# Two fp32 cross-attentions whose queries and keys stand on row tiles of the tensor engine, in place of bf16 terms stacked along the contraction

## Chip, cores and metric

The kernel runs on the 8 cores of one Trainium2 chip. Core b works on batch b alone, with no exchange between cores. The metric is the device time in microseconds (us) of the slowest core.

## What is computed

Each of 8 batches has 112 tokens `x` and 375 context tokens, both 256 wide; attention has 16 heads of 16 dimensions. Four blocks follow one another, and each needs the whole `x` of the one ahead of it. Cut to what matters:

```python
def mha(q, k, v):                       # 16 heads, d = 16, over the last axis
    scores = einsum('bqhd,bkhd->bhqk', q, k) / sqrt(16)
    return einsum('bhqk,bkhd->bqhd', softmax(scores), v)
# 0: cross-attention, both sides normalized and modulated by silu(cond)
x = x + mha(ada_ln(x) @ Wq + bq, *split(ada_ln(ctx) @ Wkv + bkv)) @ Wp + bp
# 1: self-attention with modulation and a gate
x = x + (mha(*split(modulated_ln(x) @ qkv_w + qkv_b)) @ self_o_w + self_o_b) * gate_msa
# 2: cross-attention on the raw context
x = x + mha(ln(x) @ q_w + q_b, *split(ctx @ kv_w + kv_b)) @ cross_o_w + cross_o_b
# 3: MLP with a hidden width of 1024
x = x + (gelu(modulated_ln(x) @ mlp_w1 + mlp_b1) @ mlp_w2 + mlp_b2) * gate_mlp
```

## The kernel before

Each engine has a program of its own, written out by hand, and semaphores join them; there is no scheduler, so what stands in a row in a program is what the engine does in a row. The blocks are called 0 (cross), 1 (self), 2 (cross) and the MLP. All data stays in SBUF; the weights arrive by some 20 large DMAs that SyncE issues at the start.

**A cross-attention** (a = 0 or 2) works on four groups g of four heads. For each group:

- `scores` (L382) makes the scores of two heads at a time, 112 queries by 375 keys, in PSUM banks 0 to 3, and `maximum` on VectorE (L979) takes minus the maximum of each query in two heads. A call for a pair two further on waits until the maxima of that pair of banks are taken.
- The maxima go back to the tensor engine as an operand: GpSimd splits them into two bf16 parts (L1155, L1157), `minus_maxima` (L392) transposes these, and ScalarE (L763) copies them below the queries, where they are two more rows of the contraction.
- `scores_t` (L403) makes the transposed scores, keys by queries, for a third t of the keys and the four heads of the group. With the two added rows they come out less their maximum, and ScalarE turns them into exponentials (`exponential`, L771). Banks 4 and 5 alternate.
- `values` (L415) multiplies four heads by the values, each head on its own column tile (32 columns) of the array, into bank 6, over the three thirds. A column of ones among the values gives the softmax's denominators.
- `pv_out` (ScalarE, L790) copies the result, and `divided` (VectorE, L1023 to L1030) transposes, divides and transposes back; `output` (L429) is the projection, `residual` (L1035) adds it to `x`.

**fp32 by bf16 terms.** Scores need fp32's precision. Keys and queries are each split into three bf16 parts (high, middle, low), and six products of parts stand one below the other in a contraction of 6 x 16 = 96 rows (`TERMS_K`, `TERMS_Q`), so that one bf16 pass per head does it. The price stands ahead of it. The parts of keys 0 are made by ScalarE (`key_high`, L734) and VectorE (L950 to L959) and those of keys 2 by ScalarE and GpSimd (L1170 to L1178). DMAs put the key parts in place (`stack_keys` on SyncE's queue, L1245, and `stack_middle_keys` on ScalarE's, L801: 24 of 94 KB). The query parts are made by ScalarE and VectorE (L743, L964 to L973), and a selecting matmul puts them in place (`stack`, L368: 12 bf16 matmuls a group), followed by a copy (`stacked_queries`, L750).

**Self-attention** has no such terms. It multiplies in fp32, on row tiles: head pair i stands on rows 32i to 32i+31, its even head in the first 16 rows and its odd head in the other 16 (`self_scores` L455, `self_scores_t` L465). In the profile one fp32 `matmul` call is two MATMUL records, each with a weight load of its own.

`keep_warm` (L304) issues bf16 matmuls into an idle bank, for nothing but activity. What orders the work around the change is thus the order in `tensor_program`, `cross_attention` of each engine, and the waits (`wait_ge`) in them.

## Time and profile before

| | us |
|---|---|
| median of 3 runs | 107.94 |
| lowest and highest of them | 107.62, 116.89 |
| the profiled execution | 107.37 |
| its span on core 4, the slowest, from the first to the last instruction | 105.5 |
| spans of the other cores | 103.1 to 104.0 |
| what lies outside the span | 1.87 |

The profile has the execution of core 4. Its page gives each engine's busy time, the chain of waits that ended last, and groups of instructions by line; the views used below are the groups by line and shape, the timeline (instructions in order of time, neighbours of one line merged into one row) and a table of stretches. PE is the tensor engine, PEld its weight loads, DVE VectorE, ACT ScalarE, POOL GpSimd and SP SyncE. A MATMUL record lasts until its result is out, so that records overlap: the distance between starts says what one costs in a stream, and its duration says when its reader may go.

### The profile page before, as it was taken

The page shows a single profiled execution, that of the slowest core. Times are in us where ns is not written, and L with a number is a line of the kernel's source. Part 1 is how long each engine was busy: PE and PEld are TensorE (multiplying, and loading weights), DVE is VectorE, ACT ScalarE, POOL GpSimd, SP SyncE. Part 2 cuts the span into 40 slices and gives each one's busy share as a digit, 9 for nine tenths or more (in the row PEclk, how much of TensorE's full clock was granted, in tenths as well). Part 3 has the DMA queues.
Part 4 walks back from the last instruction along what each step waited for, and adds up shares of the span by engine and source line. Part 5 has one row for each costly group of instructions (what it writes and reads, how often), then busy time and mean ns, then how long its engine had stood idle before and what let it go on. Part 6 is the DMA issues. An engine that isn't in the chain of part 4 may idle for free.

```text
span 105.5 us, 2917 instructions; the slowest of 8 cores (103.1 to 105.5 us)
## 1 busy us (share of the span) xinstructions
PE 90.3 (86%) x948; PEld 64.7 (61%) x948; DVE 53.7 (51%) x163; ACT 45.3 (43%) x98; POOL 27.8 (26%) x66
## 2 busy tenths in 40 slices
PE   0779689928979989997998999998899999799990
PEld 0679546717645646646867466696565656489960
DVE  1587798408577735342551444353977845531001
ACT  5752253412557863353234111324567887004420
POOL 6904000000204100028478500409854100020000
DMA  1779997799999894040001550000000000000001
GB/s 15 172 184 306 326 324 229 181 226 350 339 354 301 309 342 149 0 104 9 6 3 34 145 148 1 6 0 0 0 6 0 3 6 0 0 9 0 0 0 43
DMA packets 6398, 12.21 MB, mean 116 GB/s; under 512 B 850, under 2 KB 4210, under 8 KB 6127
## 3 DMA queue, kind: packets, MB, share of 16 engines
q1 hardware_dynamic: 5808, 11.65, 36.3%
q10 hardware_dynamic: 576, 0.38, 1.5%
q8 instruction: 8, 0.13, 0.5%
q14 instruction: 6, 0.05, 0.1%
HBM read 9.56 MB, written 0.11 MB: 92 GB/s over the span
## 4 chain that ended last, share of the span: by engine, by line
PE 60%; DMA 14%; DVE 9%; issue 6%; ACT 3%; SPq 2%; ACTq 1%; POOLq 1%; DVEq 1%; POOL 1%
DMA mod_w<-in_mod_w 9%; PE banks L415 7%; PE banks L403 6%; PE banks L382 5%; DMA k_stack<-k_parts 5%; PE banks L344 4%; PE banks L687 4%; PE banks L304 3%; PE banks L693 3%; PE banks L339 3%; PE banks L429 3%; DVE minus_max L979 3%; PE banks L357 2%; PE banks L482 2%; PE banks L489 2%
## 5 line engine op out<-in xcount | busy, mean ns | idle before, releaser
L979 DVE TENSOR_REDUCE minus_max<-banks 112x2 f32<-112x750 f32 x16 | 14.4, 935 | 10.4 <-PE banks L382 10.3
L771 ACT ACTIVATE prob<-banks 125x448 f32<-125x448 f32 x24 | 12.7, 544 | 6.1 <-PE banks L403 4.9
L304 PE MATMUL banks<-ident_bf 128*128 128x128 bf16 x172 | 13.0, 239 | 2.4 <-POOL ident L1186 2.4
L304 PEld LDWEIGHTS banks<-ident_bf 128*128 128x128 bf16 x172 | 11.9, 109 | 3.0 <-issue 2.7
L382 PE MATMUL banks<-k_stack,q_stack 96*112 96x375 bf16 x32 | 7.5, 331 | 3.5 <-DMA k_stack<-k_parts 1.9
L415 PE MATMUL banks<-prob,values 125*32 125x112 f32 x192 | 9.2, 269 | 0.3 <-issue 0.3
L1155 POOL CAST minus_max_parts<-minus_max 112x4 bf16<-112x4 f32 x8 | 2.4, 304 | 26.4 <-DVE minus_max L979 26.4
L1134 POOL TENSOR_TENSOR x_rstd<-x_veps,minus_half 112x1 f32<-112x1 f32 x4 | 2.2, 562 | 26.8 <-DVE x_veps L930 26.8
L403 PE MATMUL banks<-q_stack,k_stack 98*128 98x112 bf16 x96 | 8.4, 213 | 0.8 <-ACT q_stack L763 0.5
L750 ACT ACTIVATE q_stack<-banks 96x448 bf16<-96x448 f32 x8 | 4.3, 540 | 9.9 <-PE banks L368 7.7
L403 PEld LDWEIGHTS banks<-q_stack,k_stack 98*128 98x128 bf16 x96 | 5.5, 97 | 4.6 <-issue 4.2
L1149 POOL TENSOR_TENSOR w<-w,gate 128x256 f32<-128x256 f32 x8 | 5.6, 726 | 3.3 <-DVE parts_q L973 3.3
L382 PEld LDWEIGHTS banks<-k_stack,q_stack 96*112 96x112 bf16 x32 | 3.2, 129 | 5.2 <-issue 4.8
L892 DVE SCALAR_TENSOR_TENSOR mod_products<-mod_w,cond_silu_row 128x256 f32<-128x256 f32 x16 | 6.0, 416 | 0.5 <-DMA mod_w<-in_mod_w 0.4
L368 PEld LDWEIGHTS banks<-parts_q,select_q 128*96 128x96 bf16 x96 | 5.4, 123 | 1.3 <-issue 1.1
L368 PE MATMUL banks<-parts_q,select_q 128*96 128x112 bf16 x96 | 5.9, 213 | 0.1
L415 PEld LDWEIGHTS banks<-prob,values 125*32 125x32 f32 x192 | 4.1, 108 | 3.0 <-issue 1.4
L758 ACT ACTIVATE values<-banks 125x256 f32<-125x256 f32 (+1 forms) x7 | 2.7, 383 | 7.0 <-PE banks L344 7.0
L429 PE MATMUL banks<-wo,attn_t 128*112 128x256 f32 x16 | 4.9, 400 | 0.6 <-DVE attn_t L1030 0.6
L763 ACT ACTIVATE q_stack<-banks 2x448 bf16<-2x448 f32 x8 | 4.3, 537 | 1.6 <-PE banks L392 1.4
L339 PE MATMUL banks<-rows,ones 1*125 1x256 f32 (+1 forms) x14 | 4.8, 422 | 0.1
L687 PEld LDWEIGHTS banks<-x_t,w 128*128 128x128 f32 x32 | 4.4, 191 | 0.5 <-issue 0.2
(130 smaller groups left out, 159.4 us busy)
## 6 DMA issues: line engine op xcount, KB each, us to landing
mod_w<-in_mod_w SPq DMA_DIRECT2D x4, 512.0 KB, 10.3
w<-in_w SPq DMA_DIRECT2D x2, 1024.0 KB, 15.3
k_stack<-k_parts SPq DMA_DIRECT2D x20, 93.8 KB, 2.3
wo<-in_wo SPq DMA_DIRECT2D x3, 512.0 KB, 10.4
wkv<-in_wkv SPq DMA_DIRECT2D x2, 512.0 KB, 6.9
wqkv<-in_wq SPq DMA_DIRECT2D x1, 768.0 KB, 7.7
wq<-in_wq SPq DMA_DIRECT2D x2, 256.0 KB, 9.2
ada_gates<-in_ada_gates SPq DMA_DIRECT2D x1, 512.0 KB, 5.4
```

The source lines that it names most:

```text
L304: pe.matmul(ps[:, bank, 0:P], sh.ident_bf[:, :], sh.ident_bf[:, :], start=True, stop=True)
L339: pe.matmul(ps[0:KEYS[a], V_BANKS[a][t], 0:C], sh.ones[0:1, 0:KEYS[a]], row(sh, f"bv{a}"), start=True, stop=False)
L368: last = pe.matmul(ps[0:DEEP, STACK_BANK[what, g], j * T:(j + 1) * T], sh.sel[:, head % HC, w, :], sh.parts[what][:, m, w, :], start=w == ...
L382: last = pe.matmul(ps[0:T, SCORE + 2 * u + j, 0:L], sh.q_st[0:DEEP, h, :], sh.k_st[a][0:DEEP, h, 0:L], start=True, stop=True)
L403: last = pe.matmul(ps[:, SCORE_T + n % 2, j * T:(j + 1) * T], sh.k_st[a][:, h, t * KT:t * KT + P], sh.q_st[:, h, :], start=True, stop=True)
L415: last = pe.matmul(ps[j * E:(j + 1) * E, PV, 0:T], sh.v[a][:, t, g * GH + j, :], sh.prob[n % NPROB][0:KT, j * T:(j + 1) * T], start=t == 0 ...
L429: last = pe.matmul(ps[0:T, OUT_BANK[a], 0:C], sh.ot[:, g, 0:T], sh.wo[a][:, g, :], start=False, stop=g == NG - 1)
L687: last = pe.matmul(ps[:, HID_BANKS[m % len(HID_BANKS)], 0:T], sh.w1[:, c, m * P:(m + 1) * P], sh.xt[1][:, c, :], start=c == 0, stop=c == C ...
L771: act.activation(sh.prob[n % NPROB][0:KT, :], ps[0:KT, SCORE_T + n % 2, 0:GH * T], ACT.Exp, scale=SCALE).then_inc(sg.exp_done, 1)
L892: dve.scalar_tensor_tensor(sh.product[:, o, :], sh.mod_w[i][:, o, :], 1.0, sh.silu_row[:, :], ALU.mult, ALU.mult, accum_out=sh.mod_raw[:, ...
L979: dve.tensor_reduce(sh.nmax[:, h:h + 2], ps[0:T, SCORE + 2 * u:SCORE + 2 * u + 2, 0:L], AX_X, ALU.max, negate=True).then_inc(sg.max_done, 1)
L1149: pool.tensor_tensor(weights[:, k, :], weights[:, k, :], sh.gate[i][:, :], ALU.mult).then_inc(sg.gate_folded, 1)
```

## The change

The six-term stacks go, in both cross-attentions. Queries and keys stay fp32 and stand as in the self-attention, by pairs of heads on row tiles, and now even and odd heads are kept apart by zeroes.

- **Layout.** Tile (m, b) of `keys` and `queries` holds eight heads by 16 rows; in the tile of b = 0 the odd heads' rows of the queries are zero, in that of b = 1 the even heads' rows. `place_of` gives the place: heads of an even group (0, 2) stand on rows 0 to 63, those of an odd group (1, 3) on rows 64 to 127; head r = 2h + b of the group is on row tile 2 (group % 2) + h. The two heads of one call of `scores` or `scores_t` are thus on two different row tiles, and calls b = 0 and b = 1 of a group use the same two. `ORDER = [0, 1, 2, 3]` takes the groups in natural order.
- **Making them.** ScalarE writes each tile straight from PSUM with a mask as scale and a masked bias (`keys`, `queries`; keys 0 of m = 1 on VectorE). The key's free rows are set to one. The key weights are brought from order by dimension to order by head by two copies, on ScalarE for block 0 and on GpSimd for block 2; one small matmul and eight small VectorE instructions make masks and biases.
- **Maxima.** `maximum` writes into a zeroed tile laid out as 64 columns of a group. `minus_maxima` transposes it by two fp32 matmuls onto 64 rows, and VectorE adds it to the queries (`queries_minus_maxima`), so that a row of ones in the keys subtracts it. GpSimd's split and ScalarE's copy go.
- **Transposed scores.** A call now makes all three thirds for two heads (b fixed): 6 fp32 matmuls, head by head for the first two groups, third by third and head by head within it for the last two. An exponential covers one head (336 columns); there are 16 in an attention in place of 12 of 448.
- **Values** are taken a whole group at a time, 12 calls, and for the last group in two halves.
- Also: the 24 DMAs of key parts and the two of ones go, and the weights' DMAs behind them on SyncE's queue are issued earlier. Of the idle matmuls the 24 ahead of block 2's stacks and the two sixes within the attentions go. `gate(1)` moves from the end of block 1 to within the first scores of block 2, and the third part of values 2 moves to the end of block 1.

```diff
+ORDER = [0, 1, 2, 3]
+def place_of(group, r):
+    i, b = 2 * (group % 2) + r // 2, r % 2
+    return slice(i * E, (i + 1) * E), group // 2 * 2 + b
     def scores(a, g, b):
-        for j in range(2):
-            h = g * GH + 2 * u + j
-            last = pe.matmul(ps[0:T, SCORE + 2 * u + j, 0:L], sh.q_st[0:DEEP, h, :], sh.k_st[a][0:DEEP, h, 0:L], start=True, stop=True)
+        for h in range(2):
+            rows, tile = place_of(group, 2 * h + b)
+            last = pe.matmul(ps[0:T, SCORE + 2 * b + h, 0:L], sh.q[rows, tile, :], sh.k[a][rows, tile, :], start=True, stop=True)
     def minus_maxima(a, g):
-        for j in range(GH):
-            last = pe.matmul(ps[DEEP:AUG, NM, j * T:(j + 1) * T], sh.nparts[:, g * GH + j, :], sh.ident_bf[0:T, 0:T], start=True, stop=True)
+        rows = slice(group % 2 * 2 * E, (group % 2 + 1) * 2 * E)
+        for b in range(2):
+            last = pe.matmul(ps[rows, NM_BANK, b * T:(b + 1) * T], sh.nmax[:, group, b, :, :].rearrange("t h e -> t (h e)"), sh.ident[0:T, 0:T],
+                             start=True, stop=True)
+    def scores_t(a, g, b):
+        if i < NG:
+            for h in range(2):
+                if i:
+                    pe.wait_ge(sg.exp_done, base + 2 * SCORE_T_AGAIN[i] + h + 1)
+                for t in range(NT):
+                    last = transposed_score(a, g, b, h, t)
+                last.then_inc(sg.st_psum, 1)
+        else:
...
+            for t in range(NT):
+                for h in range(2):
+                    last = transposed_score(a, g, b, h, t)
...
     def cross_attention(a):                          # tensor engine
         for g in range(NG):
             scores_t(a, g, 0)
+            if g + 2 < NG:
+                scores(a, g + 2, 0)
...
+                values(a, g - 1, (0, 1), True, True)
             scores_t(a, g, 1)
...
+            if g + 2 < NG:
                 scores(a, g + 2, 1)
             if g + 1 < NG:
                 minus_maxima(a, g + 1)
...
+    def queries(a, m):                               # ScalarE
+        for b in range(2):
+            act.activation(sh.q[:, 2 * m + b, :], ps[:, Q_BANK[m], 0:T], ACT.Identity, scale=sh.mask[:, b:b + 1],
+                           bias=sh.qbias[:, a // 2 * CH + m, b:b + 1]).then_inc(sg.q_done, 1)
+    def queries_minus_maxima(a, g):                  # VectorE
+        dve.wait_ge(sg.nm_psum, a // 2 * NG + g + 1)
...
+        dve.tensor_tensor(sh.q_nm[rows, tiles, :], ps[rows, NM_BANK, 0:2 * T].rearrange("p (b t) -> p b t", t=T), sh.q[rows, tiles, :],
+                          ALU.add).then_inc(sg.nm_done, 1)
```

In the tensor engine's program of block 0, from the projected queries to the second pair of scores. Before (L357 projects the queries, L339 and L344 are the values, L368 the stacking, L382 the scores):

```order
L357 MATMUL banks<-x_t0,wq0 128x112 x4
L339 MATMUL banks<-rows,ones 125x256
L344 MATMUL banks<-wkv0,ctx_norm_t 125x256
L368 MATMUL banks<-parts_q0,select_q 96x112 x12
L344 MATMUL banks<-wkv0,ctx_norm_t 125x256
L368 MATMUL banks<-parts_q0,select_q 96x112 x12
L339 MATMUL banks<-rows,ones 125x256
L344 MATMUL banks<-wkv0,ctx_norm_t 125x256 x2
L382 MATMUL banks<-k_stack0,q_stack 112x375 x4
```

After, from the same projection on (L353 is `scores`, L366 `minus_maxima`, L372 `scores_t`):

```order
L341 MATMUL banks<-x_t0,wq0 128x112 x4
L353 MATMUL banks<-keys0,queries 112x375 x4
L320 MATMUL banks<-rows,ones 125x256
L353 MATMUL banks<-keys0,queries 112x375 x2
L325 MATMUL banks<-wkv0,ctx_norm_t 125x256 x2
L353 MATMUL banks<-keys0,queries 112x375 x2
L366 MATMUL banks<-ident,minus_max 64x112 x2
L320 MATMUL banks<-rows,ones 125x256
L325 MATMUL banks<-wkv0,ctx_norm_t 125x256 x2
L372 MATMUL banks<-queries_minus_max,keys0 125x112 x6
```

The stacking is gone from between, and the first scores stand right behind the projection; values that stood ahead of the scores now stand between and behind them.

In the tensor engine's program within the attention of block 0, the piece of one group's transposed scores with the values of the group ahead. Before:

```order
L403 MATMUL banks<-q_stack,k_stack0 128x112 x4
L415 MATMUL banks<-prob0,values0 32x112 x4
L403 MATMUL banks<-q_stack,k_stack0 128x112 x4
L415 MATMUL banks<-prob1,values0 32x112 x4
L403 MATMUL banks<-q_stack,k_stack0 128x112 x4
L415 MATMUL banks<-prob2,values0 32x112 x4
L382 MATMUL banks<-k_stack0,q_stack 112x375 x2
L392 MATMUL banks<-ident_bf,minus_max_parts 2x112 x4
```

After (L409 is `values`):

```order
L372 MATMUL banks<-queries_minus_max,keys0 125x112 x6
L353 MATMUL banks<-keys0,queries 112x375 x2
L409 MATMUL banks<-prob,values0 32x112 x12
L372 MATMUL banks<-queries_minus_max,keys0 125x112 x6
L353 MATMUL banks<-keys0,queries 112x375 x2
L366 MATMUL banks<-ident,minus_max 64x112 x2
L372 MATMUL banks<-queries_minus_max,keys0 125x112 x6
```

A group's values now stand in one block behind the first half of the next group's transposed scores, and there are fewer and larger pieces.

In VectorE's program of block 0, from the last instruction ahead of the attention to its fifth maximum. Before (L979 is the maximum, the rows ahead of it the low parts of keys and queries) and after (L907 writes keys, L913 is the maximum, L921 adds the maxima to the queries):

```order
L950 SCALAR_TENSOR_TENSOR k_rest0<-banks,cols,k_parts0 128x375
L955 CAST k_parts0<-k_rest0 128x375
L969 CAST parts_q0<-rest_q0 128x112
L959 TENSOR_TENSOR k_parts0<-k_rest0,k_parts0 128x375
L973 TENSOR_TENSOR parts_q0<-rest_q0,parts_q0 128x112
L979 TENSOR_REDUCE minus_max<-banks 112x2 x7
```

```order
L907 TENSOR_SCALAR keys<-banks,head_masks,key_bias 128x375 x2
L913 TENSOR_REDUCE minus_max<-banks 112x2 x3
L921 TENSOR_TENSOR queries_minus_max<-banks,queries 64x224
L913 TENSOR_REDUCE minus_max<-banks 112x2 x2
L921 TENSOR_TENSOR queries_minus_max<-banks,queries 64x224
```

Seven maxima stood in a row; now VectorE stands for the transposed maxima of a group between two of them.

## Rows read from the trace of the kernel before

**Rows 1.** stretches of core 4: engine busy us, clock granted, DMA share

```profile
17.00:28.20 11.20, 8.93 (x76) 5.89 (x76) 6.21 (x14) 3.51 (x8) 0.58 (x3) 1.00 0.89 255
28.20:41.70 13.50, 12.21 (x178) 7.47 (x177) 8.02 (x26) 8.78 (x19) 1.91 (x5) 1.00 0.90 304
68.90:76.90 8.00, 7.03 (x92) 5.69 (x91) 5.10 (x11) 3.41 (x7) 5.35 (x10) 1.00 0.00 0
76.90:89.00 12.10, 11.65 (x176) 7.31 (x176) 8.06 (x27) 9.49 (x20) 2.59 (x7) 1.00 0.01 3
```

**Rows 2.** timeline up to block 0's first maximum: start us, us, engine line op

```profile
11.51 0.66 ACT L831 ACTIVATE ctx_norm_t<-banks,mod 128x375 f32<-128x375 f32 x1 [1.97 <-DVE mod L901]
...
12.95 0.43 DVE L892 SCALAR_TENSOR_TENSOR mod_products<-mod_w,cond_silu_row 128x256 f32<-128x256 f32 x1 [0.43 <-DMA mod_w<-in_mod_w]
...
15.00 0.45 ACT L729 ACTIVATE x_t<-banks,mod 128x112 f32<-128x112 f32 x1 [0.40 <-DVE mod L901]
...
15.70 1.12 PE L357 MATMUL banks<-x_t,wq 128*128 128x112 f32 x8 [0.30 <-ACT x_t L729]
...
17.04 2.33 ACTq L801 DMA_DIRECT2D k_stack<-k_parts  x2
...
23.57 0.82 PE L382 MATMUL banks<-k_stack,q_stack 96*112 96x375 bf16 x4 [1.87 <-DMA k_stack<-k_parts]
...
24.17 3.64 DVE L979 TENSOR_REDUCE minus_max<-banks 112x2 f32<-112x750 f32 x4 [4.32 <-PE banks L382]
```

**Rows 3.** groups by line and shape, the stacking matmuls

```profile
L368 PE MATMUL banks<-parts_q,select_q 128*96 128x112 bf16 x96 | 5.9, 213 | 0.1
```

**Rows 4.** timeline, first transposed scores and three later turns, block 0

```profile
28.22 0.56 PE L403 MATMUL banks<-q_stack,k_stack 98*128 98x112 bf16 x8
...
31.14 0.36 PE L403 MATMUL banks<-q_stack,k_stack 98*128 98x112 bf16 x4
...
31.43 0.40 PE L415 MATMUL banks<-prob,values 125*32 125x112 f32 x8
...
31.76 0.37 PE L403 MATMUL banks<-q_stack,k_stack 98*128 98x112 bf16 x4
```

**Rows 5.** timeline, the end of block 0 and keys 2

```profile
40.69 0.83 PE L415 MATMUL banks<-prob,values 125*32 125x112 f32 x24
...
41.71 0.32 DVE L1023 STREAM_TRANSPOSE pv_blocks<-banks 128x128 f32<-128x128 f32 x1 [0.32 <-PE banks L415]
...
41.97 0.79 PE L334 MATMUL banks<-ctx_t,wkv 128*128 128x375 f32 x2
...
42.60 0.59 PE L429 MATMUL banks<-wo,attn_t 128*112 128x256 f32 x2
...
43.92 0.58 ACT L734 ACTIVATE k_parts<-banks,cols 128x375 bf16<-128x375 f32 x1 [2.95 <-PE banks L334]
...
44.39 0.57 ACT L738 ACTIVATE k_rest<-banks,cols 128x375 f32<-128x375 f32 x1
...
44.43 0.42 DVE L1035 TENSOR_TENSOR x_tokens<-banks,x_tokens 112x256 f32<-112x256 f32 x1 [1.38 <-PE banks L429]
```

**Rows 6.** timeline, the self-attention's transposed scores on row tiles

```profile
51.61 0.99 PE L465 MATMUL banks<-self_q,self_k 16*112 16x112 f32 x32
```

**Rows 7.** timeline, values of block 0: a contraction of 1 row, then of 128

```profile
27.06 0.69 PE L339 MATMUL banks<-rows,ones 1*125 1x256 f32 x2
...
27.69 0.70 PE L344 MATMUL banks<-wkv,ctx_norm_t 128*125 128x256 f32 x2
```

**Rows 8.** timeline, block 2 from its queries to the residual

```profile
68.17 1.12 PE L357 MATMUL banks<-x_t,wq 128*128 128x112 f32 x8
...
76.91 0.57 PE L403 MATMUL banks<-q_stack,k_stack 98*128 98x112 bf16 x8
...
88.99 0.32 DVE L1023 STREAM_TRANSPOSE pv_blocks<-banks 128x128 f32<-128x128 f32 x1 [0.32 <-PE banks L415]
...
91.31 0.42 DVE L1035 TENSOR_TENSOR x_tokens<-banks,x_tokens 112x256 f32<-112x256 f32 x1 [0.98 <-PE banks L429]
```

More of the change, by code:

```diff
@@ L360, in stack @@
[L360 to L377 removed]
+            last = pe.matmul(ps[:, Q_BANK[m], 0:T], sh.wq[a][:, c, m * P:(m + 1) * P], sh.xt[0][:, c, :], start=c == 0, stop=c == CH - 1)
```

538 lines of the change are left out of this document (200 added, 338 removed).

## The prediction

> **What bounds the kernel now.** I read four views, in this order. First the stretches [rows 1]: the granted clock is 1.00 in all of them (the upper of its two levels, 2.4 GHz), DMA is idle in block 2, and the tensor engine is busy for 12.21 of 13.50 us in the attention of block 0 and 11.65 of 12.10 in that of block 2, against 8.0 on VectorE and 8.8 and 9.5 on ScalarE. The attentions are paced by the tensor engine and its turns. Then the timeline up to block 0's first scores [rows 2]: the queries' projection begins at 15.70, the last DMAs of key parts are issued from 17.04 on, and the scores begin at 23.57, released by such a DMA. This is a wait for data, not for an engine. Then the groups by line [rows 3], for the stacking: 96 bf16 matmuls, 5.9 us busy. Last the timeline inside and behind the attentions [rows 4, 5, 8], where the prices of single turns are read.
>
> **Prices, from starts in a stream.** A call is one fp32 matmul of the program, two records in the trace.
> - fp32, 375 columns: 42.60 - 41.97 = 0.63 us; by columns 0.43 for 256 [rows 5]. The result is out 0.79 - 0.63 = 0.16 behind the stream's end.
> - fp32, 112 columns on row tiles: 16 calls, four a tile, start their last record 0.99 - 0.26 = 0.73 behind the first, seven distances for eight records on each tile: 0.10 a record, 0.20 a call, with four tiles at work together [rows 6]. (0.26 is what such a record lasts, the 0.16 and its 0.10.)
> - A change of shape of the array. Four bf16 matmuls take 31.43 - 31.14 = 0.29 to the next start and four fp32 calls on four column tiles 0.33, where their streams are 0.19 and 0.20: 0.1 [rows 4]. Ahead of wide fp32 weights it is more: 27.69 - 27.06 = 0.63 for a call of 0.43: 0.2 [rows 7].
> - ScalarE: scale and bias on 375 columns 0.66, on 112 columns 0.45 [rows 2]; one starts 0.1 before the last ends (43.92, 0.58; 44.39) [rows 5]. VectorE: a maximum 0.9 (3.64 for four) [rows 2], an addition out of PSUM 0.42 [rows 5].
>
> **Start of block 0.** Masks and biases put some 0.4 us of small instructions on VectorE ahead of the context's statistics, and two weight copies of 0.4 come on ScalarE (no row has this copy; its bounds are 0.3, a 256-column pass at the rate of the 112-column one, and 0.66). The context's normalized keys operand thus moves from 11.51 to about 11.9. VectorE's wait for `mod_w` at 12.95 [rows 2] hides that from `x`. But ScalarE now writes keys in two instructions of 0.56 ahead of its half of `x_t`: that starts at about 15.5 in place of 15.00. Projection 15.95 to 17.0, first queries tile out at 17.2, scores of pair (0, 0) 17.3 to 17.9, of (0, 1) to 18.6. Their maxima run 18.15 to 20.0, so the next pair starts at 19.15, then a value pair of 0.86 with its changes of shape, the fourth pair 21.05 to 21.7, maxima transposed to 22.25, three value calls with theirs to 23.9. ScalarE copies these values (24.1 to 24.5), and the program waits for that copy: transposed scores from 24.65. Before: 28.22 [rows 4]. **Term 1: -3.55 us.** What goes is the stall for key parts, and what is late next is the engine's own fp32 work.
>
> **Start of block 2.** There was no DMA to wait for: projection at 68.17, transposed scores at 76.91 [rows 8]. Now queries at 68.95 to 69.4, pairs 69.45 to 70.7, the third pair behind the first maxima 71.35 to 72.0, then `gate(1)`, three calls of 0.43 and a change: 73.5, fourth pair 73.7 to 74.3, maxima transposed 74.85, out 75.0, VectorE's addition to 75.45: 75.5. **Term 2: -1.4 us.** Values and gate moved out and in leave the end of block 1 the same to 0.1, as it waits for `x`.
>
> **The attention, group by group.** Here the calls are dearer: fp32 takes four passes where bf16 took one, and a call now spans two row tiles, so two calls at best run together. Two calls of scores: 0.63. Six of transposed scores: third by third 0.63 (three calls of 125-column weights, 0.21 each). Head by head three calls in a row stand on one tile ahead of the first for the other. If each waits until the one ahead of it has been let in, the other tile begins at 0.42 and ends at 1.04; if it is let past them, 0.63; if nothing overlaps, 1.25. No row shows a run on one tile ahead of work for another: in [rows 6] the tiles alternate. I take 1.04, the middle one, since the calls are issued one behind the other.
> - Groups 0 and 1 (also with the scores two groups on): 1.04 + 0.63, values 0.1 + 0.6 + 0.2, 1.04 + 0.63, transposed maxima 0.15 + 0.38, and then nothing hides the way back: 0.16 out, VectorE's 0.42, 0.1 of handing over and 0.1 of first weights. 5.5 us. Group 0 has no values: 4.6 in block 2; in block 0 the last third of values 0, three calls and their changes, makes it 6.05.
> - Group 2, third by third and no scores: 0.63 + 0.1 + 0.6 + 0.2 + 0.63 + 0.53 + 0.78 = 3.4.
> - Group 3 to the last values' result: 2.2 to the end of its transposed scores, 0.9 until ScalarE's second exponential-and-copy frees the bank, and 2.1 of values in two halves with an output between: 5.2.
>
> Block 0: 6.05 + 5.5 + 3.4 + 5.2 = 20.15, before 41.66 - 28.22 = 13.45 [rows 4, 5]: +6.7. Block 2: 4.6 + 5.5 + 3.4 + 5.2 = 18.7, before 88.95 - 76.91 = 12.05 [rows 8]: +6.65. **Term 3: +13.35 us.** Behind it the way to `x` is the same instructions (2.8 us to 44.43 [rows 5], 2.4 to 91.31 [rows 8]). VectorE's eight maxima and four additions are 8.9 us in an attention and ScalarE's 16 exponentials of some 0.36 are 6, both within the tensor engine's 18.7. GpSimd's split, its key parts, and the earlier DMAs lie beside other work: 0.
>
> The Trainium skill (TensorE: Matmul & The Clock Gate, Part 3) says matmuls on tiles start and end in program order, with no reordering; by it the head-by-head call is the 1.04 above. The same page gives the engine a partial reorder window through which weight loads pass; if that took whole calls along, 0.63 would stand. The rows of this trace bear out the overlap of tiles and do not decide on the order.
>
> **Sum.** -3.55 - 1.4 + 13.35 - 0.1 = +8.3. The profiled execution took 107.37 (span 105.5, 1.87 around it), which is 0.57 under the median of 107.94: 107.37 + 8.3 = **115.7 us**, 7% slower than the median. A difference of 2%, 2.2 us, is about what a measurement of this kernel can tell from none.
>
> **Rivals.**
> - A. Calls for a free tile pass those that wait for a busy one. Eight head-by-head calls (four in each attention) cost 0.41 less: 115.7 - 3.3 = 112.4. For it: in [rows 6] a call's second record does not hold up the next tiles' first, as four tiles together show. Against: there each tile had only one call ahead.
> - B. Pairs don't overlap, or the clock falls to its lower level: with half the array's rows empty and the 36 idle matmuls gone, the engine may be granted less. Pairs alone: 16 x 0.63 more for scores, 8 x 0.62 and 8 x 0.21 for transposed scores, 132 us. A fall in one attention's groups 0 to 2 doubles some 11 us of streams: 120 and more. Against: [rows 6] and a clock of 1.00 through waits of 2 us [rows 1, 2].
> - C. As A, and the changes of shape are covered by work on other tiles: about 20 in an attention at 0.1, so 4 us less: 108.4, no change. Against: [rows 4], where the gap is there between column tiles and whole rows each time.
> - D. Faster: the tensor engine's added passes vanish in what it waits for today, because the turns, not the streams, set the pace in the attention. Its four bf16 matmuls and four calls are 0.39 of streams in 0.62 [rows 4]. Then only terms 1 and 2 count, less 5 us: 102.5. It decides if a group with scores takes under 3.35 us (13.45 / 4), and the streams of scores and transposed scores alone are 2.5 to 3.3, with values and maxima 3.5 to 4.3. So it would need tiles shared by groups to overlap, which `place_of` excludes: groups g and g + 2 stand on the same rows.
> - E. The start gains less: a copy of 0.66, or a wait for the weights under it, costs 0.5 to 1: 116.5.
>
> **Chances.** Forecast with E 0.47, A 0.26, B 0.09, C 0.11, D 0.07. Faster 0.07, within 2% 0.11, slower 0.82. The range is 110.0 to 119.5: from between A and C, whose unknown is the overlap, to the forecast with nothing overlapped in the head-by-head calls (+1.7), with E and some of a slower clock.
>
> **What would show it.** Right: first scores near 17.3, first transposed scores near 24.65 and 75.5; one head-by-head call's starts on the second tile 0.4 behind the first's; distances between groups of 5.5 and 3.4 us; the tensor engine waiting some 0.7 us for VectorE's addition once in each group; the clock at 1.00. Wrong: groups 0 and 1 under 4.7 us (A), a distance between scores' paired records of over 0.1 us (B), or VectorE's maxima running one behind the other throughout, which would mean that they and not the tensor engine set the pace.

## The result, and the profile after

The changed kernel takes **153.42 us** (median; 153.23 to 153.59), the kernel before 108.63 us beside it: a ratio of **1.422, 95% interval 1.415 to 1.428**. The prediction said 115.7 us, at most 119.5. The direction was right; the size was missed by 37.7 us, and 153 lay only in the open end of rival B ("120 and more"), which had 0.09 for both its halves. The profiled execution took 153.23 us; its slowest core is core 1, with a span of 151.7. In single executions of either kernel some cores get a lower clock than in the others and take longer (the kernel before once took 116.89 us), and the ratio leaves those out.

The stretches of the changed kernel's core 1, the view of [rows 1] (stretch, its length, busy time and instructions of PE, PEld, DVE, ACT and POOL, granted clock, DMA share, GB/s):

```profile
0.00:17.90 17.90, 13.05 (x100) 11.27 (x101) 12.34 (x52) 6.54 (x14) 5.12 (x17) 1.00 0.85 243
17.90:29.50 11.60, 10.53 (x32) 5.28 (x32) 3.96 (x5) 1.54 (x5) 1.09 (x2) 0.62 1.00 344
29.50:67.70 38.20, 35.80 (x241) 25.32 (x242) 10.43 (x33) 8.06 (x21) 0.00 (x0) 0.54 0.09 34
67.70:88.00 20.30, 18.79 (x184) 12.93 (x182) 8.32 (x23) 6.76 (x15) 5.54 (x14) 1.00 0.01 2
88.00:101.50 13.50, 11.15 (x55) 6.17 (x54) 4.63 (x10) 3.04 (x8) 2.87 (x5) 0.79 0.01 1
101.50:137.20 35.70, 32.25 (x231) 23.52 (x232) 11.30 (x36) 8.75 (x21) 3.83 (x6) 0.51 0.00 1
137.20:151.70 14.50, 11.10 (x106) 9.54 (x104) 2.40 (x7) 3.27 (x9) 0.54 (x1) 1.00 0.03 10
```

and the same view cut where the clock changes:

```profile
20.60:65.00 44.40, 41.11 (x251) 27.35 (x250) 11.81 (x34) 8.38 (x22) 1.09 (x2) 0.50 0.29 100
65.00:95.70 30.70, 27.39 (x236) 18.70 (x235) 12.23 (x33) 9.86 (x22) 6.07 (x15) 1.00 0.01 2
95.70:136.70 41.00, 36.99 (x248) 25.54 (x242) 12.88 (x37) 9.14 (x22) 6.17 (x9) 0.50 0.00 1
```

And the two lines of the profile's page that show it in forty slices:

```profile
PE   4797799799998988997989988889799789799992
...
PEclk9999975555555555599999999655555555559999
```

Read the granted clock first, the last column but two. It was 1.00 in every stretch of [rows 1]. (The trace holds no clock record for that core 4. Its transposed scores last 213 ns each, as on cores 3 and 5, whose records say 1.00 throughout.) Now it falls to 0.50, the lower of the two levels (1.2 GHz in place of 2.4), within 3 us of the first scores of each cross-attention, and comes back just ahead of the residual. Ahead of the two falls the engine is busy for 2.52 of 2.70 us (17.90 to 20.60) and for 3.05 of 4.00 (91.70 to 95.70), and at the lower level it isn't idle either: in 29.50:67.70 it is busy for 35.80 of 38.20 us, a larger share than in the attention before (12.21 of 13.50). The Trainium skill (TensorE: Matmul & The Clock Gate, Part 1) ties the lower level to the engine being idle; by it the clock would have stood at 1.00 here. The trace disagrees, and the measurement decides: a high busy share alone does not hold the clock.

The timeline, start and duration in us, with the rows that answer to [rows 2], [rows 6] and [rows 8]:

```profile
12.04 0.66 ACT L774 ACTIVATE ctx_norm_t<-banks,mod 128x375 f32<-128x375 f32 x1
...
15.76 0.44 ACT L697 ACTIVATE x_t<-banks,mod 128x112 f32<-128x112 f32 x1
...
16.45 1.12 PE L341 MATMUL banks<-x_t,wq 128*128 128x112 f32 x8 [0.43 <-ACT x_t L697]
...
17.92 1.52 PE L353 MATMUL banks<-keys,queries 32*112 32x375 f32 x8 [0.34 <-ACT queries L708]
...
20.00 1.00 PE L353 MATMUL banks<-keys,queries 32*112 32x375 f32 x4 [0.17 <-DVE minus_max L913]
...
20.93 2.07 PE L325 MATMUL banks<-wkv,ctx_norm_t 128*125 128x256 f32 x4
...
22.93 1.60 PE L353 MATMUL banks<-keys,queries 32*112 32x375 f32 x4
...
29.55 1.71 PE L372 MATMUL banks<-queries_minus_max,keys 32*125 32x112 f32 x10 [0.94 <-ACT values L716]
...
67.77 0.42 DVE L978 TENSOR_TENSOR x_tokens<-banks,x_tokens 112x256 f32<-112x256 f32 x1 [1.57 <-PE banks L424]
...
74.95 0.99 PE L460 MATMUL banks<-self_q,self_k 16*112 16x112 f32 x32
...
87.43 0.42 DVE L978 TENSOR_TENSOR x_tokens<-banks,x_tokens 112x256 f32<-112x256 f32 x1 [1.52 <-PE banks L484]
...
91.75 1.12 PE L341 MATMUL banks<-x_t,wq 128*128 128x112 f32 x8 [0.28 <-issue]
...
101.65 0.73 PE L372 MATMUL banks<-queries_minus_max,keys 32*125 32x112 f32 x2 [0.71 <-DVE queries_minus_max L921]
...
137.18 0.42 DVE L978 TENSOR_TENSOR x_tokens<-banks,x_tokens 112x256 f32<-112x256 f32 x1 [1.31 <-PE banks L424]
```

Scores begin at 17.92 in place of 23.57, so the start did gain. Then the same group of two calls of scores takes 1.00 at 20.00 and 1.60 at 22.93: the clock falls between their starts. Four records of values' matmuls take 2.07 us at 20.93, against 1.13 at full clock (below). The first transposed scores come at 29.55, later than the 28.22 of before.

The time is accounted for from milestone to milestone. The residual of block 1 in the kernel before, same line as [rows 5]:

```profile
64.09 0.42 DVE L1035 TENSOR_TENSOR x_tokens<-banks,x_tokens 112x256 f32<-112x256 f32 x1 [1.52 <-PE banks L489]
```

| stretch | before, us | after, us | difference |
|---|---|---|---|
| start to block 0's first transposed scores | 28.22 | 29.55 | +1.3 |
| from there to residual 0 | 16.21 | 38.22 | +22.0 |
| residual 0 to residual 1 (self-attention) | 19.66 | 19.66 | 0.0 |
| residual 1 to block 2's first transposed scores | 12.82 | 14.22 | +1.4 |
| from there to residual 2 | 14.40 | 35.53 | +21.1 |
| residual 2 to the end of the span | 14.2 | 14.5 | +0.3 |

Sum +46.2, which is 151.7 - 105.5. The self-attention is the same to 0.01 us. Its transposed scores, on row tiles of 16 rows, last 0.99 as in [rows 6], so a short stretch on row tiles runs at full clock.

The groups that are new, which answer to [rows 3] and [rows 4], and the engine's longest waits (us in total, times, longest):

```profile
L372 PE MATMUL banks<-queries_minus_max,keys 32*125 32x112 f32 x192 | 29.8, 431 | 5.6 <-DVE queries_minus_max L921 4.7
...
L353 PE MATMUL banks<-keys,queries 32*112 32x375 f32 x64 | 24.5, 725 | 1.4 <-DVE minus_max L913 0.7
```

```profile
PE banks L372 <- DVE queries_minus_max L921: 4.7, 6, 0.8
```

The six waits of 0.7 to 0.8 us for VectorE's addition are there as predicted. They are 4.7 us of 152, and part of the forecast.

### The profile page after: what moved, and what is told of

Read it like the earlier page. It is cut to its first block, busy times and chain, and to the rows that moved or that the text cites. A ratio compares the mean times of both kernels' runs of the same rounds, so it can differ in the third digit from the quotient of the medians.

```text
span 151.7 us, 2765 instructions; the slowest of 8 cores (143.9 to 151.7 us)
## 1 busy us (share of the span) xinstructions
PE 132.7 (87%) x946; PEld 94.0 (62%) x946; DVE 53.4 (35%) x162; ACT 38.0 (25%) x90; POOL 19.0 (13%) x44
## 4 chain that ended last, share of the span: by engine, by line
PE 71%; DVE 8%; issue 7%; DMA 6%; ACT 2%; SPq 2%; POOL 1%; DVEq 1%; POOLq 0%; ACTq 0%
PE banks L372 17%; PE banks L353 12%; PE banks L409 8%; DMA mod_w<-in_mod_w 6%; PE banks L366 5%; PE banks L325 5%; PE banks L424 4%; PE banks L655 2%; PE banks L661 2%; PE banks L320 2%; DVE queries_minus_max L921 2%; PE banks L484 1%; PE banks L477 1%; PE banks L432 1%; PE banks L297 1%
## 5 line engine op out<-in xcount | busy, mean ns | idle before, releaser
L372 PE MATMUL banks<-queries_minus_max,keys 32*125 32x112 f32 x192 | 29.8, 431 | 5.6 <-DVE queries_minus_max L921 4.7
L372 PEld LDWEIGHTS banks<-queries_minus_max,keys 32*125 32x125 f32 x192 | 26.0, 319 | 11.6 <-issue 11.5
L353 PE MATMUL banks<-keys,queries 32*112 32x375 f32 x64 | 24.5, 725 | 1.4 <-DVE minus_max L913 0.7
L723 ACT ACTIVATE prob<-banks 125x336 f32<-125x336 f32 x32 | 14.0, 450 | 46.0 <-PE banks L372 45.1
L913 DVE TENSOR_REDUCE minus_max<-banks 112x2 f32<-112x750 f32 x16 | 14.8, 935 | 20.4 <-PE banks L353 20.3
L409 PE MATMUL banks<-prob,values 125*32 125x112 f32 x192 | 13.4, 394 | 1.7 <-ACT pv L742 1.7
L921 DVE TENSOR_TENSOR queries_minus_max<-banks,queries 64x224 f32<-64x224 f32 x8 | 3.1, 389 | 32.9 <-PE banks L366 32.9
L409 PEld LDWEIGHTS banks<-prob,values 125*32 125x32 f32 x192 | 9.5, 165 | 6.8 <-issue 6.8
L353 PEld LDWEIGHTS banks<-keys,queries 32*112 32x112 f32 x64 | 10.8, 251 | 4.4 <-issue 4.0
L366 PEld LDWEIGHTS banks<-ident,minus_max 112*64 112x64 f32 x32 | 5.3, 218 | 6.8 <-issue 6.8
L366 PE MATMUL banks<-ident,minus_max 112*64 112x112 f32 x32 | 8.1, 408 | 0.0
L325 PE MATMUL banks<-wkv,ctx_norm_t 128*125 128x256 f32 x12 | 6.6, 684 | 0.0
## 6 DMA issues: line engine op xcount, KB each, us to landing
wq<-in_wq SPq DMA_DIRECT2D x2, 256.0 KB, 11.9
```

The costliest lines, as they stand in the source:

```text
L325: last = pe.matmul(ps[0:KT, bank, 0:C], source[:, c, t * KT:(t + 1) * KT], sh.wkv[a][:, c, C:2 * C], start=False, stop=c == CH - 1)
L353: last = pe.matmul(ps[0:T, SCORE + 2 * b + h, 0:L], sh.q[rows, tile, :], sh.k[a][rows, tile, :], start=True, stop=True)
L366: last = pe.matmul(ps[rows, NM_BANK, b * T:(b + 1) * T], sh.nmax[:, group, b, :, :].rearrange("t h e -> t (h e)"), sh.ident[0:T, 0:T], sta ...
L372: return pe.matmul(ps[0:KT, SCORE_T[2 * g + b][h], t * T:(t + 1) * T], sh.k[a][rows, tile, t * KT:(t + 1) * KT], sh.q_nm[rows, tile, :], s ...
L409: last = pe.matmul(ps[r * E:(r + 1) * E, PV, 0:T], sh.v[a][:, t, group * GH + r, :], prob[0:KT, t * T:(t + 1) * T], start=t == 0, stop=t = ...
L723: act.activation(prob_of(sh, e)[0:KT, :], ps[0:KT, SCORE_T[i][k], 0:NT * T], ACT.Exp, scale=SCALE).then_inc(sg.exp_done, 1)
```

## Experiments

Four theories. **1, rows:** the row-tiled fp32 matmuls put too few of the array's 128 rows to work, and the granted clock follows that. **2, idleness:** the new waits, or the 36 idle matmuls that the change dropped, let it fall. **3, zeros:** half of the operands' rows hold zeros. **4, side by side:** it is two calls at work on two tiles at once that lowers it. Where a kernel leaves out part of the computation, its expectation says which. The kernel before, run beside each of them on the same chip, took 108.2 to 111.4 us (medians).

### e4_dense: no zeros (theory 3)

```
-            dve.tensor_reduce(sh.mask[:, b:b + 1], by_half[:, b, :, :], mybir.AxisListType.XY, ALU.add)
+            dve.tensor_reduce(sh.mask[:, b:b + 1], sh.ident[:, :], mybir.AxisListType.X, ALU.add)
```

> The masks by which the odd heads' rows are zero in one layout and the even heads' in the other are all ones, so that no operand row is zero (each head's scores then sum over two heads, and the maxima's row is no longer one times the maximum). Instructions, order and waits are the same. Theory 3 (the clock falls because half of the operands' rows hold zeros): it holds at 1.00, about 116 us. Theories 1 and 2: no change from 153.4 within 2%.

Measured: **153.38 us** (151.52 to 153.67), the cores' clocks 0.72 to 0.82, against 0.72 to 0.79 in the changed kernel. Theory 3 falls.

### e2b_full_rows, e7_full_scores, e8_full_transposed: 128 rows (theory 1)

```
-            last = pe.matmul(..., sh.q[rows, tile, :], sh.k[a][rows, tile, :], start=True, stop=True)
+            last = pe.matmul(..., sh.q[:, tile, :], sh.k[a][:, tile, :], start=True, stop=True)
...
-        return pe.matmul(..., sh.k[a][rows, tile, t * KT:(t + 1) * KT], sh.q_nm[rows, tile, :],
+        return pe.matmul(..., sh.k[a][:, tile, t * KT:(t + 1) * KT], sh.q[:, tile, :],
```

e2b has both edits, e7 the first, e8 the second.

> Scores and transposed scores multiply all 128 rows of their layout tile in place of 32 (the transposed scores take the queries without the maxima, so the subtraction of the maxima is left out, each head's scores sum over four heads, and the exponential's scale is a sixteenth). Number, order and waits of all instructions are the same; only the pairs can't overlap. Theory 1 (the rows in use set the clock): it holds at 1.00 and the time is about 132 us, the value that the prediction worked out for pairs that don't overlap, so less than the 153.4 of the changed kernel although more is streamed one behind the other. Theory 2 (waits and missing idle matmuls), or any cause that does not lie in the rows: the clock stays at 0.50 through the attentions, and the serial calls cost twice 16, about 180 us.

Measured: **137.73 us** (136.54 to 138.91), ratio to before 1.287 (1.268 to 1.306), and every core's clock at 0.99 or 1.00. Core 1 in two stretches, from before its first transposed scores to residual 0, and block 2's attention:

```profile
27.00:57.90 30.90, 28.55 (x243) 21.02 (x244) 10.82 (x34) 8.58 (x23) 0.00 (x0) 1.00 0.20 72
...
92.00:120.00 28.00, 24.73 (x227) 18.02 (x225) 10.77 (x34) 8.79 (x21) 3.51 (x6) 1.00 0.01 1
```

and its wait for VectorE's addition:

```profile
PE banks L372 <- DVE queries_minus_max L921: 4.7, 6, 0.8
```

Same instructions, same order, the same waits for this addition to the last tenth, only calls that use more rows and can't overlap: the clock holds, and it is 15.7 us faster than the changed kernel although it streams more one behind the other. That speaks for theory 1, and in this kernel the waits are not what lowers the clock.

> Only the scores multiply all 128 rows (each head's scores sum over four heads, and the exponential's scale is a sixteenth); the transposed scores stay on row tiles. It adds 16 x 0.63 = 10.1 us to the prediction's sum: 125.8 us if the scores' rows are enough to hold the clock at 1.00; with the clock lower in part of an attention 130 to 150; at 0.50 throughout as in the changed kernel 153.4 + 20 = 173 us. At a full clock its head-by-head transposed scores also show the disputed call: the second tile begins 0.4 us behind the first and the call is 1.04 us (as forecast), or sooner and down to 0.63 (rival A).

> Only the transposed scores multiply all 128 rows (the subtraction of the maxima is left out, each sums over four heads, the exponential's scale is a sixteenth); the scores stay on row tiles in pairs. It adds 8 x 0.21 + 8 x 0.62 = 6.6 us to the prediction's sum: 122.3 us if that holds the clock at 1.00, 130 to 150 with the clock lower in part, at 0.50 throughout 153.4 + 13 = 166 us.

Measured: e7 **139.72 us** (135.35 to 139.96), clocks 0.92 to 1.00; e8 **149.68 us** (149.22 to 150.64), clocks from 0.84 to 1.00 in one execution. So either half does part of it. Of e8 the cores tell most (us from the first to the last instruction, mean granted clock):

```profile
core 1: 126.7 us, clock 1.000
core 2: 137.5 us, clock 0.913
...
core 4: 144.6 us, clock 0.858
core 5: 147.7 us, clock 0.836
```

One program, one execution, 126.7 or 147.7 us: a kernel near the edge gets the full clock on some cores and not on others, and its time is that of the unluckiest. It is not the batch that a core works on: core 4 took 144.6 us here and 127.0 in the next execution. The undisturbed cores also show the change's own work at full clock. Core 1 of e8, whose scores are those of the changed kernel:

```profile
17.89 1.52 PE L353 MATMUL banks<-keys,queries 32*112 32x375 f32 x8 [0.35 <-ACT queries L708]
...
20.79 1.13 PE L325 MATMUL banks<-wkv,ctx_norm_t 128*125 128x256 f32 x4
...
25.89 1.53 PE L372 MATMUL banks<-queries,keys 128*125 128x112 f32 x12 [0.94 <-ACT values L716]
...
53.87 0.42 DVE L978 TENSOR_TENSOR x_tokens<-banks,x_tokens 112x256 f32<-112x256 f32 x1 [1.39 <-PE banks L424]
...
73.54 0.42 DVE L978 TENSOR_TENSOR x_tokens<-banks,x_tokens 112x256 f32<-112x256 f32 x1 [1.52 <-PE banks L484]
...
77.70 1.11 PE L341 MATMUL banks<-x_t,wq 128*128 128x112 f32 x8
...
85.23 0.99 PE L372 MATMUL banks<-queries,keys 128*125 128x112 f32 x7 [0.70 <-DVE queries_minus_max L921]
...
112.19 0.42 DVE L978 TENSOR_TENSOR x_tokens<-banks,x_tokens 112x256 f32<-112x256 f32 x1 [0.98 <-PE banks L424]
```

Core 4 of e7 (block 0 at clock 1.00), whose transposed scores are those of the changed kernel, first head by head, then third by third:

```profile
28.02 1.19 PE L372 MATMUL banks<-queries_minus_max,keys 32*125 32x112 f32 x12 [0.94 <-ACT values L716]
...
42.98 0.91 PE L372 MATMUL banks<-queries_minus_max,keys 32*125 32x112 f32 x12 [0.74 <-DVE queries_minus_max L921]
...
46.72 0.91 PE L372 MATMUL banks<-queries_minus_max,keys 32*125 32x112 f32 x12 [0.75 <-ACT prob L723]
```

Each row ends with its last record, which takes 0.27, so the starts spread over 0.92 and 0.64 us, against 1.26 with full rows (1.53 less 0.27). The records of the first group one by one, starts in us (two tiles, told apart by their pace of 0.109 each):

```
28.022 28.191 28.300 28.306 28.410 28.505 28.519 28.614 28.628 28.723 28.832 28.941
```

The second tile's first record is 28.306, 0.28 behind the first tile's, and the last starts at 28.941: 0.92 and 0.10 of stream, 1.02 us for the call. The first tile's records are those at 28.022, 28.191, 28.300, 28.410, 28.519 and 28.628, two to a call, so its third call starts at 28.519: the fourth call of the program, on the free tile, has started ahead of the third.

### e3b_filler4, e3c_filler12: idle matmuls between the row-tiled ones

```
+    def filler(bank, count):
+        for _ in range(count):
+            pe.matmul(ps[:, bank, 384:512], sh.ident_bf[:, :], sh.ident_bf[:, :], start=True, stop=True)
...
+        filler(SCORE + 2 * b, 4)
         for h in range(2):
             rows, tile = place_of(group, 2 * h + b)
```

and in the same way ahead of transposed scores and transposed maxima; 12 in place of 4 in e3c.

> Four idle bf16 matmuls of 128 rows and 128 columns on constants are put ahead of each half of transposed scores, each call of scores and each transposed maxima, behind their waits, 20 places in an attention. They stream 4 x 0.053 = 0.21 us a place at the upper clock, with a change of shape before and after some 0.4. Theory 1 (rows in use): the clock rises for part or all, 115.7 + 40 x 0.4 = 132 us if it holds at 1.00 throughout, 135 to 165 if for part. Theory 2 (idle time of the engine): the filling lies behind the waits and shortens none, so the clock stays at 0.50 and the time is 153.4 + 40 x 0.55 = 175 us.

> The same places with twelve idle matmuls each, 0.64 us a place at the upper clock, with changes of shape 0.8. Theory 1: the clock holds at 1.00, 115.7 + 40 x 0.8 = 148 us, and the attentions less their filling give the row work's own time at full clock (20 and 19 us as predicted, or less where calls pass each other). Theory 2: the clock stays at 0.50, 153.4 + 40 x 1.4 = 209 us.

Measured: e3b **169.98 us** (166.89 to 172.28), clocks 0.72 to 0.86. e3c **166.10 us** (154.69 to 166.20), with one core at 0.89 in three executions of four and the other cores at 0.99 to 1.00, with spans of 149.3 to 153.2 us. In e3c's profiled execution:

```profile
core 0: 150.2 us, clock 1.000
core 1: 164.5 us, clock 0.886
```

Twelve idle matmuls of 128 rows bring the clock back on nearly all cores, four don't, and 12 cost less than 4 in time. By itself e3b lies nearer to theory 2's 175 us than to theory 1's 165 at most; e3c tells the two apart, with 148 against 209 expected and spans of 149.6 to 150.7 us on seven cores of its profiled execution. The filling stands behind the waits, so it removes none: e3c's core 0 waits the same 4.7 us for VectorE's addition at a clock of 1.00. Its scores and transposed scores are the changed kernel's own, so it isn't working on row tiles as such that lowers the clock either. The remedy costs about as much as it gives: of core 0's 150.2 us some 30 are filling (an estimate, by the 119 us worked out below for the changed kernel's span at full clock).

### e5_before_no_idle, e6_idle_back: the idle matmuls that the change dropped (theory 2)

```
e5, from the kernel before:
-            if g == NG - 2:
-                keep_warm(SPARE_BANK, 6)
...
-    keep_warm(SPLIT_BANK["q2", 0], 12)
...
-    keep_warm(IDLE_SCORE_BANK, 24)
e6, from the changed kernel:
+            if g == NG - 2:
+                keep_warm(SPARE_BANK, 6)
...
     scores(2, 0, 0)
+    keep_warm(IDLE_SCORE_BANK, 24)
```

> The kernel before without 48 of its idle matmuls: the 6 in each cross-attention, the 24 between block 2's first scores and the 12 ahead of its projection. Theory 2 (the change's fall comes from the idle matmuls that went out and from waits): the clock falls in an attention here too, and with about 12 us at half rate the time is 115 to 125 us. Theory 1: bf16 matmuls over 128 rows and four-tile work stay, the clock holds at 1.00, and the time is 106.5 to 109, no change.

> The changed kernel with the 36 idle matmuls that it dropped put back: 24 behind block 2's first scores, 6 in each cross-attention's third group. If the dropped idle matmuls are what lets the clock fall (theory 2), block 2 at least should hold 1.00 and the time come down by some 15 us, to about 138. If it is the rows in use (theory 1), the 24 delay a start by 1.3 and 0.3 + 0.3 more at the clock that stands there: 153.4 + 2 = 155.5 us.

Measured: e6 **152.0 us** (150.61 to 153.35): putting them back changes nothing that can be told, so they are not what the change lost. But e5 took **114.39 us** (109.68 to 119.05) against 108.2 (106.07 to 109.77), and its clock falls in short stretches. By its time alone this would not be settled, since the kernel before took 116.89 us once. The clocks settle it: over all cores and executions 3 of e5's 32 mean clocks are at 1.00, against 40 of 56 of the kernel before beside it. The line of core 4 in its profile's page:

```profile
PEclk9999999999999976995799999995999995799999
```

On seven of its eight cores the clock is at 0.50 in a part of 65 to 77 us, between block 1 and block 2's attention, where 36 of the 48 idle matmuls had stood. Core 0 in one such stretch, first e5, then the kernel before:

```profile
65.70:69.00 3.30, 2.07 (x13) 1.84 (x13) 1.48 (x6) 0.71 (x2) 0.00 (x0) 0.51 0.02 5
```

```profile
65.70:69.00 3.30, 3.27 (x49) 2.98 (x47) 1.48 (x7) 0.74 (x3) 0.00 (x0) 1.00 0.02 5
```

Theory 1 as written had expected no change and missed. What theory 2 describes does exist, ahead of block 2 in the kernel before, where idle matmuls fill idle time and earn their place; it is not what holds the changed kernel's attentions down. One reading fits both, that the clock goes by how much of the array is at work over a stretch, idle time and empty rows alike; it is argued, not shown.

### e10_same_tile, e11_half_rows, e11b_half_rows: 32 and 64 rows, one call behind the other (theory 4)

```
e10, in scores and transposed scores:
-            rows, tile = place_of(group, 2 * h + b)
+            rows, tile = place_of(group, b)
e11:
+            tile, rows = place_of(group, b)[1], slice(group % 2 * 2 * E, (group % 2 + 1) * 2 * E)
```

> The second head of each pair takes the operands of the first, on the same row tile, so its calls run behind the first's and not beside them (half the heads' scores are left out of the computation). Theory 1 (few rows in use lower the clock): 32 of 128 rows work at a time, fewer than in the changed kernel, so the clock stays at 0.50 in both attentions, and the serial calls cost about 16 x 2 at the lower clock less the overlap already missing: 175 to 185 us. Theory 4 (it is two calls at work side by side on two tiles that lowers it): the clock is at 1.00 and the time about 134 us, as with all 128 rows.

> Scores and transposed scores multiply the 64 rows of their group in place of 32 (each head's scores sum over two heads, the exponential's scale is a sixteenth), one call behind the other. Theory 1, as the number of rows at work at a time: that is 64 as in the changed kernel's pairs, so the clock should be at 0.50 for most of the attentions, 165 to 180 us. Theory 4 (calls side by side): 1.00 and about 134 us.

> The kernel with 64 rows once more, for a profile like its other runs (183.5 to 188.0 us): theory 1 has the clock at 0.50 through both attentions as with 32 rows one behind the other (186.8 us), or in a part of them higher, since 64 rows work; 1.00 in the self-attention between.

Measured: e10 **186.77 us** (186.32 to 188.67), all cores at 0.67 to 0.69. Its two attentions with their starts, core 4:

```profile
17.90:35.00 17.10, 15.84 (x38) 8.96 (x39) 4.05 (x5) 1.84 (x6) 1.08 (x2) 0.54 0.90 313
35.00:80.00 45.00, 43.07 (x214) 31.16 (x212) 9.38 (x29) 7.79 (x20) 0.00 (x0) 0.50 0.00 1
...
120.00:165.00 45.00, 41.41 (x215) 31.27 (x214) 10.51 (x31) 8.34 (x20) 4.42 (x7) 0.50 0.00 1
```

Nothing runs side by side here and the clock is at its lower level all the same: theory 4 falls. Against e2b this is the same serial program with 32 rows in place of 128, at 186.8 us in place of 137.7. With 64 rows, e11b took **184.28 us** (183.60 to 185.17), the clock between, from 0.70 to 0.83 by core (e11: 183.5 to 188.0, and one execution of 381.68, told of at the end). Its slowest core gains little; its spans in the profiled execution go from 159.0 to 182.1 us, e10's from 183.2 to 184.8. Theory 1's 165 to 180 us for 64 rows was missed by 4. By number of rows, one call behind the other, the mean clocks were 0.67 to 0.69, then 0.70 to 0.83, then 0.99 to 1.00.

### e1_order, e9_alternate, e12_order_alternate, e13_order_alternate_filler4: the change's own work, placed otherwise

```
e1:
-ORDER = [0, 1, 2, 3]
+ORDER = [0, 2, 1, 3]
e9, in scores_t, all groups as the last two:
+        if i in SCORE_T_AGAIN:
+            pe.wait_ge(sg.exp_done, base + 2 * SCORE_T_AGAIN[i] + 2)
+        for t in range(NT):
+            for h in range(2):
+                last = transposed_score(a, g, b, h, t)
```

e12 has both, e13 both and e3b's filling.

> The groups are taken in the order 0, 2, 1, 3 in place of 0, 1, 2, 3, so that the scores issued between two halves of a group's transposed scores stand on the other two row tiles. Theory 1 (the granted clock falls because the cross-attentions' matmuls occupy two of four row tiles at a time): four tiles now work side by side in part of the attention, the clock should be at 1.00 for more of it, and the time come down well below 153.4, to some 112 to 140 us. Theory 2 (the clock falls because of waits and of the idle matmuls that went out): the clock stays at 0.50 in both attentions, and only the overlap is gained: eight pairs of scores of about 1.26 us at the lower clock beside transposed scores, 8 x 1.0 = 8 less, about 145 us.

> The transposed scores of the first two groups go third by third, their two tiles in turn, as in the last two, in place of three calls on one tile and then three on the other; both banks are waited for together. The clock is expected at 0.50 in the attentions as in the changed kernel. If calls are issued strictly one behind the other (the prediction's 1.04 in place of 0.63 at full clock), it saves 8 x 0.82 = 6.6 us at the lower clock: about 147 us. If calls pass those that wait for a busy tile (rival A), nothing changes: 153.4 within 1%.

> The groups in the order 0, 2, 1, 3 and all transposed scores third by third, as in the two runs that had one of these. Theory 1: more tiles at work together, the clock at 1.00 in more of the attentions than in either, and the time between 120 and 145 us. If the two gains only add at the lower clock: 153.4 - 4.3 - 4.3 = 145 us. At 1.00 throughout it would be about 118 us.

> The same with four idle matmuls of 128 rows and 128 columns at each of the 20 places of an attention, as in the run with four of them. Theory 1: row tiles filled better and full rows between together hold the clock at 1.00 for most cores, 130 to 140 us. If such a dose still doesn't do, 160 us (170.0 of the run with four, less 9).

Measured: e1 **149.14 us** (146.27 to 150.12), e9 **149.07** (145.13 to 150.75), e12 **145.59** (144.72 to 145.95), e13 **168.03** (157.01 to 168.22). The two placements give 4.3 and 4.4 us, and together 7.8. e1 shows in one execution

```profile
core 1: 148.6 us, clock 0.724
core 2: 127.8 us, clock 0.880
```

core 2 with its first attention at the upper level up to the last transposed scores, as no core had it in the changed kernel's profiled execution, but most cores stay low. Theory 1's 112 to 140 us for e1 was missed, and the 145 worked out for an overlap at the lower clock is nearer. For e12 theory 1 had hoped for 120 to 145 us; what came is the sum of the two gains at the lower clock, 145. Its cores lie at 0.73 to 0.89, the changed kernel's at 0.72 to 0.79, so the clock moves the right way and far too little. e13 missed both its values: 130 to 140 for theory 1, and 160 if the dose didn't do. No version came near the kernel before; the best that computes the reference, e12, is 37 us slower.

## Why the prediction was wrong, step by step

- **The step that failed** is the clock: the sum takes it at 1.00 in both attentions and has no term for it. In its place the runs showed 0.50 for 44.4 and 41.0 us of core 1's span, which cost some 32 us of the 37.7 missed. It stood in the prediction as rival B's second half, "the clock falls to its lower level". That had the right place and, of its two reasons, one that the runs bear out ("half the array's rows empty": e2b, e10) and one that they don't ("the 36 idle matmuls gone": e6). But it shared a chance of 0.09, and was dismissed on [rows 6] and on "a clock of 1.00 through waits of 2 us". The first is 1 us of row-tiled work, with four tiles at once, between full-row work; the second is about waits, and e2b has this kernel's waits at full clock. Neither bore on a whole attention on two tiles. Its price, "120 and more", was one attention's groups 0 to 2, which by its own 11 us is 127. The clock fell in both attentions, on every core.
- **What the clock costs.** Taking the changed kernel at full clock as e8's core 1 less what its full rows add: 8 head-by-head calls at 1.26 - 0.92 = 0.34 and 8 third-by-third at 1.26 - 0.64 = 0.62, so 126.7 - 7.7 = 119.0 of span. e7's core 4 gives 130.6 - 16 x 0.63 = 120.5, of which some 1.5 us come from a stretch of block 2 at 0.50. With the 1.87 around the span: **about 121 us, an estimate**. It is good to some 2 us: what a full-row call adds beside row-tiled ones was not measured, and e2b's core 1, whose attentions take 29.99 and 28.52 us from the first transposed scores to the residual, less 4 x 0.63 and 3.84 in each, gives 1.5 less. Of the 45.9 us between the two profiled executions (107.37 and 153.23) some 13.5 are thus the change's instructions and 32 the clock.
- **Term 1** (-3.55; transposed scores at 24.65): 25.89 at full clock, so -2.3. The rows before it came in the order foretold, scores at 17.89 in place of 17.3, because ScalarE's half of `x_t` began later (15.76 for 15.5) and the projection 0.7 behind that, as in [rows 2], where 0.45 had been taken. The other 0.6 is spread: in e8's core 1 the third pair of scores begins at 19.98 (19.15 foretold) and the value calls behind the transposed maxima at 23.19 (22.25). With the clock: +1.3.
- **Term 2** (-1.4): held at full clock. From the projection to the first transposed scores 85.23 - 77.70 = 7.53 against 7.33 predicted, and the projection itself begins 0.1 later behind residual 1 than before: -1.1. With the clock: +1.4.
- **Term 3** (+6.7 and +6.65): from the first transposed scores to the residual, e8's 27.98 and 26.96 less 4 x 0.34 + 4 x 0.62 = 3.84 each are 24.1 and 23.1, against 16.21 and 14.40 before: **+7.9 and +8.7 at full clock, an estimate** (from e2b in the same way +7.4 and +7.8). The method was right and 2 to 3 us short in both together. The third-by-third call is 0.64 + 0.10 = 0.74, not 0.63. Group 2 took 46.72 - 42.98 = 3.74 us on e7's core 4 and not 3.4, and group 1 took 6.64 on e8's core 1, 6.0 without its full rows, and not 5.5. Of that the prediction's own rounding is 0.05 to 0.07 a group: its terms add up to 5.55 and 3.47.
- **The disputed call.** The forecast was right on the size, 1.04 against 1.02 measured, but in part by luck. It had the second tile wait until the third call was let in, at 0.42. The second tile began at 0.28 and the third call at 0.50, so a call for a free tile does pass one that waits, as in rival A, but not at once; and its three calls then took 0.74 and not 0.62, which made up for the early start. The order of starts that the prediction took from the Trainium skill (TensorE: Matmul & The Clock Gate, Part 3) does not hold in this call. Rival A's size (0.63) falls at full clock. At the lower clock e9 was to give 6.6 us by the forecast and 0 by rival A; it gave 4.4. The changed kernel's own trace accounts for that without the clock: the starts of its eight head-by-head calls spread over 1.71 us on average and those of its third-by-third calls over 1.19, and eight times the difference is 4.2.
- **Rival B's first half** ("pairs don't overlap", 132 us) didn't come: the eight records of two pairs at 17.92 take 1.52 us, where 2.5 of streams would stand in a row. e2b is the kernel in which it holds, 137.7 us at full clock. **C and D** (108.4 and 102.5 us) lie 12 us and more under the estimate at full clock. **E** (the start gains less, by 0.5 to 1) came in its size, 1.2, and in its cause only in part: the two weight copies took 1.09 us together and not 0.8, which moved the context's normalized keys operand to 12.04 from the 11.9 foretold.
- **What would show it:** the waits of 0.7 us at VectorE's addition came (six, 4.7 us). The clock at 1.00 did not, and with it the distances between groups: 10.2 and 9.7 us for groups 0 and 1 of block 0.

## What to carry to other kernels

TensorE's busy share is not enough to tell its clock: before moving work to row tiles, count the rows at work together over the stretch, and where matmuls of 32 rows take over a whole stage, price it at both levels of the clock and give the lower one a chance of its own. A cheap probe decides such a case: run the same program with full rows, even with wrong operands, and see whether the clock comes back. When a kernel sits near the edge of the full clock its cores differ (126.7 and 147.7 us in one execution), so look at all cores' clocks before trusting a gain of a few per cent.

## What the runs showed of the hardware

- In these two attentions the granted clock went by rows at work, not by busy time, waits or zeros in the data: the same serial program with calls of 32, 64 and 128 rows had mean clocks of 0.67 to 0.69, 0.70 to 0.83 and 0.99 to 1.00 (e10, e11b, e2b), and all-nonzero operands left it as it was (e4). It also fell, in the kernel before, where idle matmuls that had filled idle time were gone (e5). No record shows what is counted.
- fp32 calls on two row tiles truly overlap: 0.64 us of starts for six calls with the tiles in turn (e7), 0.92 with three on one and then three on the other, 1.26 with full rows (e8). Starts are not in program order: on e7's core 4 the fourth call, on a free tile, started at 28.306 and the third, on the busy one, at 28.519.
- In one of e11's four executions (381.68 us, its profiled one) the matmuls were long on every core, while ScalarE's exponentials took 451 ns as always. The views print a clock of 1.00 for it, but its trace holds no clock record, and its page has no line for the clock. The same line in that execution and in the same kernel's later run:

```profile
L353 PE MATMUL banks<-keys,queries 64*112 64x375 f32 x64 | 76.0, 1493 | 0.0
```

```profile
L353 PE MATMUL banks<-keys,queries 64*112 64x375 f32 x64 | 34.4, 682 | 0.7 <-ACT queries L708 0.7
```

The idle matmuls of that execution's core 7 start 210 ns apart (median), where the later run's start 107 ns apart at the lower level and 56 at the upper. A printed clock of 1.00 can thus stand for a missing record; the matmuls' own durations are the check. What slowed them stays open.
